# Inputs loaded in another order, and modulation rows computed for both batches in two partitions and spread through DRAM

### What is the reference?

```python
mod = (_silu(L0_c) @ L0_wmod).reshape(L0_c.shape[0], 6, 1, -1)
sa, ca, ga, sb, cb, gb = (mod[:, 0], mod[:, 1], mod[:, 2], mod[:, 3], mod[:, 4], mod[:, 5])
ga = (2 * (ga >= 0) - 1) * jnp.maximum(jnp.abs(ga), 0.25)
gb = (2 * (gb >= 0) - 1) * jnp.maximum(jnp.abs(gb), 0.25)
h = _layernorm(x, axis=-1) * (1 + ca) + sa
x = x + ga * _L0_attn_ref(h, ...)   # q, k, v, rotation, chunked linear attention with decay, gated group norm, Wo
h = _layernorm(x, axis=-1) * (1 + cb) + sb
x = x + gb * _L0_ffn_ref(h, ...)    # router over 16 experts, 4 per token, and a shared expert
return x
```

### Which lines change?

The four rows of both batches are now computed at once: the stationary operand is c itself, with two columns, so that a product gives one row per batch in partitions 0 and 1. Two products of 512 columns are left, two copies by ScalarE, and one set of gate steps by VectorE in two partitions. The result (2 x 1024 values, held in a part of h2T that isn't in use yet) is stored to DRAM by SyncE and read back once per batch into all 128 partitions. The copy of c over 128 columns is gone. The scaling of Wo for the first batch stands one round later, and waits for the rows that were read back; the load of the expert weights is issued behind them on the same queue. SyncE's queue now also carries Wq, Wk and Wv, between parts of x, and the later parts of x stand behind constants that are used before them; ScalarE applies silu to c ahead of four of its loads. The hunk with the semaphores' names is left out.

```diff
@@ -66,6 +66,7 @@
     y_rows = nc.dram_tensor("y_rows", [(NQ + NJ) * P, D], F32, kind="Internal").ap()
+    mod_stored = nc.dram_tensor("mod_stored", [B, 4 * D], F32, kind="Internal").ap()
     with ExitStack() as ctx, ExitStack() as attention, ExitStack() as routing:
@@ -184,9 +185,10 @@
-        c_rows = o_n_all[:, :, :, :].rearrange("p b h d -> p (b h d)").rearrange("p (k b t) -> p k b t", k=KC, b=B)
+        h2T_start = h2T[0:B, :, :].rearrange("b k t -> b (k t)")
+        mod_flat = h2T_start[:, 0:4 * D].rearrange("b (i d) -> b i d", d=D)
         w_o = h2_all
-        gate_sgn, gate_mag = xn2_all, h2_scaled_all
+        gate_sgn, gate_mag = [h2T_start[:, i * D:(i + 2) * D].rearrange("b (i d) -> b i d", d=D) for i in (4, 6)]
         w_g1T = o_sq[0][0:HD, :, :].rearrange("p h d -> p (h d)")
...
@@ -309,6 +311,9 @@
+        def mod_bank(i):
+            return bank[i][0:B, :]
+
         def down_bank(q, t):
@@ -347,21 +352,29 @@
             x_rows = x.rearrange("(b j p) d -> p b j d", b=B, p=P)
-            for i in range(3):
-                for b in range(B):
-                    sp.dma_start(x_all[:, b * NCH + x_parts[i]:b * NCH + x_parts[i + 1], :],
-                                 x_rows[:, b, x_parts[i]:x_parts[i + 1], :]).then_inc(x_in[i], 16)
-                if i == 0:
-                    sp.dma_start(ident[:, :], ident_in).then_inc(ident_in_done, 16)
-                    sp.dma_start(rope_t[:, :, :, :], rope.rearrange("(j p) s d -> p j s d", p=P)).then_inc(consts_in, 16)
-                    sp.dma_start(head_mask_t[:, :], head_mask).then_inc(consts_in, 16)
-                    sp.dma_start(decay_k_t[:, :], decay_k).then_inc(consts_in, 16)
-                if i == 1:
-                    sp.dma_start(norm_col[:, :], norm_w).then_inc(consts_in, 16)
-                    sp.dma_start(state_mask_t[:, :, :], state_mask).then_inc(consts_in, 16)
+
+            def load_x(i, b):
+                sp.dma_start(x_all[:, b * NCH + x_parts[i]:b * NCH + x_parts[i + 1], :],
+                             x_rows[:, b, x_parts[i]:x_parts[i + 1], :]).then_inc(x_in[i], 16)
+
+            for b in range(B):
+                load_x(0, b)
+            sp.dma_start(ident[:, :], ident_in).then_inc(ident_in_done, 16)
+            sp.dma_start(w_qk[:, :, 0:D], Wq.rearrange("(k p) n -> p k n", p=P)).then_inc(w_qk_in, 16)
+            sp.dma_start(w_qk[:, :, D:2 * D], Wk.rearrange("(k p) n -> p k n", p=P)).then_inc(w_qk_in, 16)
+            sp.dma_start(rope_t[:, :, :, :], rope.rearrange("(j p) s d -> p j s d", p=P)).then_inc(consts_in, 16)
+            sp.dma_start(head_mask_t[:, :], head_mask).then_inc(consts_in, 16)
+            sp.dma_start(w_vg[:, :, 0:D], Wv.rearrange("(k p) n -> p k n", p=P)).then_inc(w_v_in, 16)
+            sp.dma_start(decay_k_t[:, :], decay_k).then_inc(consts_in, 16)
+            for b in range(B):
+                load_x(1, b)
+            sp.dma_start(norm_col[:, :], norm_w).then_inc(consts_in, 16)
+            sp.dma_start(state_mask_t[:, :, :], state_mask).then_inc(consts_in, 16)
             sp.dma_start(decay_t[:, :, :, :], decay).then_inc(decay_in, 16)
...
             sp.dma_start(decay_s_t[:, :], decay_s).then_inc(decay_in, 16)
+            for b in range(B):
+                load_x(2, b)
             sp.dma_start(w_r[:, :, :], router_w.rearrange("(k p) e -> p k e", p=P)).then_inc(w_r_in, 16)
@@ -370,6 +383,11 @@
                 sp.dma_start(ws_d[ST * i:ST * (i + 1), SF, :], shared_d[SF * P:SI, :]).then_inc(ws_in, 16)
+            sp.wait_ge(mod_steps, 5)
+            sp.dma_start(mod_stored[:, :], mod_flat.rearrange("b i d -> b (i d)")).then_inc(mod_out, 16)
+            sp.wait_ge(mod_out, 16)
+            for b in range(B):
+                sp.dma_start(mod_rows[b][:, :, :].rearrange("p i d -> p (i d)"), mod_stored[b, :].partition_broadcast(P)).then_inc(mod_in, 16)
             sp.dma_start(w_gu[:, :, :, :], expert_gu.rearrange("e (k p) n -> p e k n", p=P)).then_inc(w_e_in, 16)
@@ -400,13 +418,10 @@
             act.dma_start(w_mod[:, :, 0:2 * D], wmod.rearrange("(k p) n -> p k n", p=P)[:, :, 0:2 * D]).then_inc(w_cols_in, 16)
-            act.dma_start(w_qk[:, :, 0:D], Wq.rearrange("(k p) n -> p k n", p=P)).then_inc(w_qk_in, 16)
-            act.dma_start(w_qk[:, :, D:2 * D], Wk.rearrange("(k p) n -> p k n", p=P)).then_inc(w_qk_in, 16)
+            act.wait_ge(c_in, 16)
+            act.activation(c_silu[:, :, :], c_raw[:, :, :], ACT.Silu).then_inc(c_silu_done, 1)
             act.dma_start(w_g1[:, :, :], Wg1.rearrange("(k p) n -> p k n", p=P)).then_inc(w_g_in, 16)
             act.dma_start(w_g2, Wg2).then_inc(w_g_in, 16)
-            act.dma_start(w_vg[:, :, 0:D], Wv.rearrange("(k p) n -> p k n", p=P)).then_inc(w_v_in, 16)
-            act.wait_ge(c_in, 16)
-            act.activation(c_silu[:, :, :], c_raw[:, :, :], ACT.Silu).then_inc(c_silu_done, 1)
             act.dma_start(w_mod[:, :, 2 * D:6 * D], wmod.rearrange("(k p) n -> p k n", p=P)[:, :, 2 * D:6 * D]).then_inc(w_rows_in, 16)
@@ -418,8 +433,7 @@
                     act.wait_ge(mod_rows_ready, i + 1)
-                    act.copy(mod_rows[i // 2][:, i % 2 * 2:i % 2 * 2 + 2, :],
-                             score_bank[i][:, :, :].rearrange("p a t -> p (a t)").rearrange("p (i d) -> p i d", d=D)).then_inc(mod_copied, 1)
+                    act.copy(mod_flat[:, 2 * i:2 * i + 2, :], mod_bank(i).rearrange("b (i d) -> b i d", d=D)).then_inc(mod_copied, 1)
@@ -581,8 +595,6 @@
                 copy_fill(s - 3, 0)
-                copy_mod(s - 2, 2)
-                copy_mod(s - 2, 3)
                 modulate(s)
@@ -699,7 +711,7 @@
                 if k == 0:
-                    pool.wait_ge(mod_rows_done, B)
+                    pool.wait_ge(mod_in, 16 * B)
                 pool.tensor_tensor(h2_scaled[k % B], xn2[k % B], mod_rows[k % B][:, 2, :], ALU.mult).then_inc(h2_scaled_done, 1)
@@ -768,8 +780,6 @@
         def _(dve):
-            dve.wait_ge(c_silu_done, 1)
-            dve.tensor_copy(c_rows, c_silu[:, :, :].unsqueeze(3).to_broadcast([P, KC, B, P])).then_inc(c_rows_done, 1)
             counted = 0
@@ -804,26 +814,25 @@
-            def gate_rows(k, b):
+            def gate_rows(k):
                 if live(k, 0, 0):
-                    if b == 0:
-                        dve.wait_ge(consts_in, 16 * 5)
-                        dve.tensor_scalar(norm_scale[:, :], norm_col[:, :], 0.5, None, ALU.mult).then_inc(mod_cols_done, 1)
-                    dve.wait_ge(mod_copied, 2 * b + 2)
-                    g = mod_rows[b][:, 0:4:3, :]
-                    dve.tensor_scalar(gate_sgn[:, :, :], g, 0.0, 2.0, ALU.is_ge, ALU.mult).then_inc(mod_steps, 1)
-                    dve.wait_ge(mod_steps, 4 * b + 1)
-                    dve.scalar_tensor_tensor(gate_mag[:, :, :], gate_sgn[:, :, :], 1.0, g, ALU.subtract, ALU.mult).then_inc(mod_steps, 1)
-                    dve.wait_ge(mod_steps, 4 * b + 2)
-                    dve.tensor_scalar(gate_mag[:, :, :], gate_mag[:, :, :], GATE_MIN, None, ALU.max).then_inc(mod_steps, 1)
-                    dve.wait_ge(mod_steps, 4 * b + 3)
-                    dve.scalar_tensor_tensor(g, gate_sgn[:, :, :], 1.0, gate_mag[:, :, :], ALU.subtract, ALU.mult).then_inc(mod_steps, 1)
-                    dve.tensor_scalar(mod_rows[b][:, 2, :], mod_rows[b][:, 2, :], 1.0, None, ALU.add).then_inc(mod_rows_done, 1)
+                    dve.wait_ge(consts_in, 16 * 5)
+                    dve.tensor_scalar(norm_scale[:, :], norm_col[:, :], 0.5, None, ALU.mult).then_inc(mod_cols_done, 1)
+                    dve.wait_ge(mod_copied, 2)
+                    g = mod_flat[:, 0:4:3, :]
+                    dve.tensor_scalar(mod_flat[:, 2, :], mod_flat[:, 2, :], 1.0, None, ALU.add).then_inc(mod_steps, 1)
+                    dve.tensor_scalar(gate_sgn, g, 0.0, 2.0, ALU.is_ge, ALU.mult).then_inc(mod_steps, 1)
+                    dve.wait_ge(mod_steps, 2)
+                    dve.scalar_tensor_tensor(gate_mag, gate_sgn, 1.0, g, ALU.subtract, ALU.mult).then_inc(mod_steps, 1)
+                    dve.wait_ge(mod_steps, 3)
+                    dve.tensor_scalar(gate_mag, gate_mag, GATE_MIN, None, ALU.max).then_inc(mod_steps, 1)
+                    dve.wait_ge(mod_steps, 4)
+                    dve.scalar_tensor_tensor(g, gate_sgn, 1.0, gate_mag, ALU.subtract, ALU.mult).then_inc(mod_steps, 1)
...
                     dve.wait_ge(w_o_in, 16)
-                    dve.wait_ge(mod_steps, 4 * b + 4)
+                    dve.wait_ge(mod_in, 16 * B)
                     dve.tensor_tensor(w_og[b][:, :, :], w_o[:, :, :], mod_rows[b][:, 0, :].unsqueeze(1).to_broadcast([P, KC, D]),
@@ -864,7 +873,7 @@
                     dve.wait_ge(decay_in, 16 * 3)
-                    dve.wait_ge(mod_copied, 2 * B)
+                    dve.wait_ge(mod_copied, 2)
                 at_least(dve, o_ready, k - 1)
@@ -996,9 +1005,8 @@
                 statistics(s - 2, 1, [1, 2])
-                scale_wo(s - 3, 0)
+                scale_wo(s - 4, 0)
```

(19 more changed lines are left out.)

### Where does the old version spend its time?

The page is one execution under the profiler, slowest core; times in us unless marked ns, Lnnn a source line. Parts: engine busy times, 40 slices in busy tenths (PEclk is TensorE's granted clock), DMA queues, the critical chain, the costliest instruction groups (busy, mean ns, idle before and its releaser), DMA issues.

```text
span 519.9 us, 9720 instructions
## 1 busy us (share of the span) xinstructions
PE 491.4 (95%) x2778; PEld 323.7 (62%) x2778; DVE 307.3 (59%) x872; ACT 209.1 (40%) x552; POOL 320.8 (62%) x326
## 2 busy tenths in 40 slices
PE   4998999999999887997999999999999999999996
PEld 3454666666666444743677777777777767745645
DVE  1489999899899534999022222223222222279996
ACT  2355566556564243152233334343433333324030
POOL 2337988788786465022467777777777777666140
PEclk9999999999999999999999999999999999999999
DMA  9992000000000002720133333333333333339811
GB/s 273 363 376 92 1 23 12 21 11 13 21 11 22 12 10 63 135 48 0 42 91 103 103 104 105 103 100 103 104 102 104 106 106 99 94 106 351 299 35 61
DMA packets 36214, 51.06 MB, mean 98 GB/s; under 512 B 6523, under 2 KB 29963, under 8 KB 36043
## 3 DMA queue, kind: packets, MB, share of 16 engines
q1 hardware_dynamic: 26651, 27.12, 17.0%
q0 software_dynamic: 7584, 20.72, 12.9%
q10 hardware_dynamic: 1936, 2.65, 1.6%
HBM read 35.93 MB, written 14.55 MB: 97 GB/s over the span
## 4 chain that ended last, share of the span: by engine, by line
PE 44%; POOL 24%; issue 15%; DVE 13%; DMA 2%; ACT 1%; SPq 0%; DVEq 0%; POOLq 0%
POOL xg L747 11%; PE score_bank L1393 11%; POOL y_rows L752 11%; PE x_bank L1214 5%; PE v_bank L1228 4%; DVE row_hot L1059 3%; PE o_bank L1283 2%; PE y_bank L1344 2%; DVE blk_hot L1060 2%; PE score_bank L1257 2%; PE o_bank L1460 2%; PE y_bank L1460 2%; DVE probs_all L869 2%; PE y_bank L1375 1%; PE o_bank L1280 1%
## 5 line engine op out<-in xcount | busy, mean ns | idle before, releaser
L1087 DVE TENSOR_TENSOR hid<-sg,score_bank 128x176 f32<-128x176 f32 x79 | 26.7, 338 | 154.2 <-ACT sg L610 154.2
L1510 PE MATMUL score_bank<-w_gu,xeT 128*128 x316 | 106.7, 460 | 0.7 <-ACT xeT L606 0.7
L752 POOL DMA_INDIRECT y_rows<-ys,choice_of x79 | 78.0, 988 | 30.0 <-issue 21.6
L747 POOL DMA_INDIRECT xg<-h_rows,token_of x79 | 76.7, 971 | 29.0 <-issue 23.2
L1393 PE MATMUL score_bank<-h2T,ws_gu 128*128 128x512 f32 x160 | 73.1, 598 | 1.7 <-DVE probs_all L869 1.7
L719 POOL TENSOR_TENSOR s_hid<-s_silu,s_up 128x512 f32<-128x512 f32 (+1 forms) x24 | 35.1, 1469 | 63.2 <-ACT s_up L552 48.0
L1510 PEld LDWEIGHTS score_bank<-w_gu,xeT 128*128 128x128 f32 x316 | 53.8, 190 | 17.7 <-issue 0.9
L686 POOL TENSOR_TENSOR rms<-ss_eps,half_neg 128x16 f32<-128x16 f32 x16 | 46.6, 2910 | 20.5 <-DVE ss_eps L908 20.3
L1393 PEld LDWEIGHTS score_bank<-h2T,ws_gu 128*128 128x128 f32 x160 | 29.1, 190 | 31.4 <-issue 31.2
L610 ACT ACTIVATE sg<-score_bank 128x176 f32<-128x176 f32 x79 | 25.1, 317 | 57.8 <-PE score_bank L1510 57.8
L1528 PE MATMUL o_bank<-w_d,hidT 88*128 x160 | 41.2, 379 | 0.0
(11 more groups left out here) (192 smaller groups left out, 908.7 us busy)
## 6 DMA issues: line engine op xcount, KB each, us to landing
w_gu<-y_rows SPq DMA_DIRECT2D x16, 512.0 KB, 5.9
w_gu<-in_expert_gu SPq DMA_DIRECT2D x1, 5632.0 KB
w_d<-in_expert_d SPq DMA_DIRECT2D x1, 2816.0 KB
h_rows<-h SPq DMA_DIRECT2D x16, 128.0 KB, 1.7
out_rows<-result SPq DMA_DIRECT2D x16, 128.0 KB, 1.7
x_all<-in_x SPq DMA_DIRECT2D x2, 640.0 KB, 9.4
ws_gu<-in_shared_gu SPq DMA_DIRECT2D x2, 640.0 KB, 8.9
xg<-h_rows,token_of POOLq DMA_INDIRECT x79, 2.8
```

What stands on the lines that cost most here:

```text
L747: pool.indirect_dma_start(xg[s % 4][:, :], None, h2_rows, bass.IndirectOffsetOnAxis(ap=token_of[:, s:s + 1], axis=0)).then_inc(gathered[s ...
L752: pool.indirect_dma_start(y_rows, bass.IndirectOffsetOnAxis(ap=choice_of[:, s:s + 1], axis=0), ys[s % 4][:, :], None).then_inc(y_stored[s ...
L1510: last = pe.matmul(bank[2 + (u + 1) % 2][:, 0:2 * I_E], xeT[(u + 1) % 2][:, k, :], w_gu_flat[:, bass.ds(e * (KC * 2 * I_E) + k * 2 * I_E, ...
```

### How long did it take before?

| what | value |
|---|---|
| time before, median of 3 runs | 524.43 us (521.86 to 524.61) |
| the profiled execution, its own time | 521.71 us |
| span of the profile | 519.9 us |
| PE busy | 491.4 us (95%) |
| DVE busy | 307.3 us (59%) |
| ACT busy | 209.1 us (40%) |
| POOL busy | 320.8 us (62%) |
| expert weights w_gu, one load on the queue of SyncE | 5632.0 KB |

### What happened to the run time?

Faster: a run takes 0.56% less time than it did.

The change made the kernel a little faster: 520.8 us, the median of five executions (518.61 to 521.37), against 524.43 us, also of five (521.86 to 524.81), a ratio of 0.9944 with a 95% interval of 0.9919 to 0.9969, or about 3 us. The same kernel, run ten times more on another chip, gave 0.9971 (0.9947 to 0.9996). The executions of both kernels fall into heaps 2 to 3 us apart that mostly go with the mean granted clock of PE: at 0.997 the kernel before took 521.3 to 522.6 us on the chips of this study and the kernel after 518.6 to 519.0; at 0.989 to 0.990 the kernel before took about 524, and at 0.986 to 0.990 the kernel after 520.8 to 522.2; three of the fifteen executions of the kernel after, at 0.983, took 523.4 to 523.6.

A forecast was written before the change was run, and what follows sets the result against it. The order of work on PE and DVE in the first 50 us was taken to decide, with DVE the bound from 40 us; 1.5 + 3.5 + 0 = 5.0 us, less half a microsecond for slack, gave 519.9 us (516.8 to 523.6).

The forecast's parts named there:

- the half microsecond taken off for slack: Taken off the sum of 5.0 us, for slack that absorbs part of the gain.
- The term for PE's two products: PE ahead of the first scores: two of four modulation-row products go, 3.45 us on the chain, of which 1.5 us counted.
- The term for the gate steps: DVE from 42.25 to 45.95: the second batch's gate steps, 3.7 us on the chain, go whole; 3.5 us counted.
- The term for the loads: Start of the kernel: first input tiles and weights arrive about when they did, so loading in order brings 0 us.
- The store and the broadcast of the rows: Added store and 1 MB broadcast, expected well before the first scaling of Wo, now a step later.
- The expert weights: Their 5.6 MB load starts after the broadcast, some 10 us later than before; its reader is far behind.
- The case named as the strongest way to a slower kernel: Stored and spread rows come late in the queue, DVE stands still before Wo's scaling, about 528 us; slower given 0.10.

### Why was the prediction right about the time, and where its sum went wrong?

The kernel was forecast at 519.9 us, faster by 4.5, and came out at 520.8, faster by 2.9 to 3.6. The direction held, and the time lies in the range given, 516.8 to 523.6. None of the three terms behind it had the right size: 1.5 us for work taken off PE, 3.5 for work taken off VectorE and 0 for the loads measured -0.4, 1.7 and 1.2 on the start of the pipeline, 2.5 in sum where the prediction had 5.0. That the total came near is in part luck: two terms were too large, and the one that was put at nothing made up for a part of that; the half microsecond taken off for slack did the same.

**What made it faster.** Two things, each shown by itself: the first tile's inputs landed about 1.2 us earlier, and the second batch's gate steps no longer held up PE. With only the loads reordered the kernel ran at 0.9972 of the old time, with every tile 1.2 to 1.3 us ahead to the end. With only the second batch's gate steps left out of the old kernel, it ran at 0.9952, with nothing changed from the second to the fourth tile and the fifth and all later tiles 1.4 to 1.9 us ahead. 1.2 and 1.7, less the 0.4 lost on PE, are 2.5; the full change leads by 2.7 at the fifth tile, and executions at the same mean clock of 0.997 differ by about 3 us (521.3 to 522.6 for the old kernel, 518.6 to 519.0 for the new).

On the time itself the second half is weaker than on the tiles. With only the modulation rows changed (the gate steps and PE's two products both gone) and the old loads, the kernel ran at 1.0008 (0.9988 to 1.0028): its profile is 1.8 us ahead at the last tile and loses that from 170 us on, by a low clock. The loads alone gave 0.9972 and the whole change, measured twice, 0.9944 and 0.9971. So the times show a gain for the loads by themselves and for leaving out the gate steps by themselves. That the changed rows add to the loads is shown by the tiles and by the best executions, not by the medians.

**The term for PE's two products: forecast 1.5 us, measured a loss of 0.4.** The prediction saw the 3.45 us of two products on the chain ahead of the first scores and expected less than half of them back, since VectorE was full. It got none. From the second tile to the third the four profiles without the products need 11.4 to 11.5 us, the four with both 11.0 to 11.1, and the one with a single product 9.9. Without the products PE stands still 2.09 us until the third tile's normalized rows come, the granted clock falls to 0.73 for 25 to 30 us in the new kernel, and the next operations (scores, transposes, query and key product) take 4.92 us, where they took 3.28. With the rows changed and the loads left alone, the scores began 1.56 us earlier and the product behind them started 0.09 us later than before. Putting one useless product of 1.7 us back closed the wait to 0.28 us, held the clock at 1.00 there, and gave the lowest ratio of the study, 0.9915 of the old time, though with an interval (0.9891 to 0.9940) that meets the new kernel's. With both products back the ratio was 0.9980 (0.9954 to 1.0006), beside 0.9971 for the new kernel on the same chip. In the profiles this fall followed the wait in all four that had it; in none of five without it, with one or two products in that place, did the clock fall there.

**The term for the gate steps: forecast 3.5 us, measured 1.7 to 2.5.** The chain of waits went through 3.7 us of VectorE's work from 42.25 to 45.95, and the prediction took that for what it was worth, calling the stretch bound by VectorE, which was busy 9.71 of 10 us. But the engine behind the end of the attention part is PE, as the profile after shows by a busy PE for the whole of 40 to 50 us: what the steps cost is the time that PE waited for the rotation behind them, and that was one wait of 1.57 us in the old profile. Removing them moved the fifth tile by 1.7 us; the 2.5 is by the ratio of all executions. The cost isn't always that small: with the steps put back into the new kernel PE waited 1.99 us, the clock fell behind that wait, and the work behind took 1.8 us more, 3.7 in all. With the steps left out of the old kernel all of ten executions kept a mean clock of 0.993 or more, while more than half of the old kernel's on the same chip took about 2 us longer, mostly at a lower one. So the forecast's size can appear in an execution, but by the clock and not by VectorE.

**The term for the loads: forecast 0, measured 1.2 us.** The first x tile was said to arrive about when it did. It arrived 5.53 us into the span instead of 6.75. Its own place in SyncE's queue was already first; what changed around it was that ScalarE's queue no longer sent Wq, Wk and Wv right behind the first weights, while x was on its way, and that the silu of c ran at 2.65 us instead of 5.62. No run separates the two, but the profiles say that both were needed: in the old kernel PE's small products for shift and scale, which waited for that silu, ended at 9.51 us, and the first tile's transposes behind them started at 9.94, once the normalized tile was there. By these rows an earlier x alone would give 0.4 us at most, and an earlier silu alone nothing. The lead isn't the same in every execution: the silu of the first tile's q and k began at 15.4, 15.1 and 14.8 us in three profiles with the old order and at 14.0 to 14.8 in six with the new one, 0.8 us earlier on average.

**What held.** The store and the broadcast of the rows came in time: the store is issued at 29.72 us and the two broadcasts at 31.14, behind it; these land about 5 us later, and the scaling of Wo starts at 40.71. The expert weights start at 32.01 instead of 21.76 and hold nobody up: from the last tile's residual to the end of the span the new kernel takes 324.5 us, the old one 324.2. The case named as the strongest way to a slower kernel (528 us), VectorE standing still in front of Wo's scaling, did not occur.

**The clock as such.** The Trainium skill, TensorE: Matmul & The Clock Gate, What's actually happening, states that a clock gate is set by how busy PE was of late and has a half and a full rate, 1.2 and 2.4 GHz. The traces agree: the query and key product takes 3.4 to 3.8 us at the start of every profile and 1.88 in most places later, and 2.1 to 2.8 where the rate changed within it. The same section says that when it changes can differ from run to run for one kernel. That, too, shows here: two executions of the unchanged new kernel differ by 2.9 us at the second tile, through a fall of the clock from 20 us on that only one of them has.

**What stays open.** This early fall is in three of the six profiles with the new order of loads and in none of three with the old; that is too few to blame the order. In one of the three PE also waited 0.89 us for Wk at its first query and key product (0.56 us for other inputs in the rest), so the new order has little to spare there. A fall from 170 to 180 us is in four of the profiles (0.83 instead of 1.00) and takes 1.6 to 1.7 us: in the first profile of the new kernel it is why a lead of 2.9 us at the thirteenth tile's residual is 1.2 at the next. All nine profiles have the same wait of 1.65 us in front of it. The old kernel and the new one:

```profile
173.42 1.95 PE L1393 MATMUL score_bank<-h2T,ws_gu 128*128 128x512 f32 x4 [1.65 <-DVE probs_all L869]
```

```profile
170.56 3.62 PE L1401 MATMUL score_bank<-h2T,ws_gu 128*128 128x512 f32 x4 [1.65 <-issue]
```

The four with the fall are among the six with the changed rows, and none of the three with the old rows has it. Whether the rows cause it or chance does wasn't tested; if the rows do, it is a cost of the change of about 1.7 us that the prediction had no term for. And the two measurements of the whole change, 0.9944 and 0.9971, agree within their intervals but leave its size between 0.04 and 0.8%.

### What carries over to other kernels?

Work that stands on the chain is worth only what the next engine waits for it: look up the idle time in front of the consumer (here PE, 1.57 us behind 3.7 us of gate steps) and take that for the gain, to be checked by a run. Before taking short work off PE, ask whether it fills a wait; here 3.4 us of products hid a wait of 2.1 us, and without them the clock fell and took the gain back, while one of the two left in place kept the clock there and cost nothing that showed. The first tile's inputs lead the whole pipeline, so a microsecond won there can come off the end (with the loads alone 1.2 us did; in the old kernel without the second gate steps 0.7 us at the first tile was gone at the second); look at what the other queues move at that moment, not only at the tile's own place in its queue.

### What did the runs show of the hardware that was not expected?

A wait of 2.09 us on PE, behind 6 to 8 us of unbroken work, was followed by a mean granted clock of 0.66 over the next 5 us in each of four profiles, and one of 1.99 us by the same (in the run with the gate steps put back). It cost 1.65 us of longer operations where it was measured against the same operations at full clock. Shorter waits are not so plain. One of 1.57 us, in two profiles, had no fall behind it; one of 1.65 us at 168 to 177 us is in all nine profiles, and the clock fell behind it in four; one of 0.9 to 1.2 us ahead of the first tile's rotated transposes is in every profile, and the clock was low behind it in three of nine. So the length of the wait alone doesn't decide at 1.65 us. The executions of one kernel of 520 us spread over 1.7 to 5 us here, and the mean granted clock of each (0.983 to 0.997) mostly tells which part of the spread it is in.
